# Two-layer transformer kernel: the first expert layer moved ahead of the dense layer, with its rows gathered during the dense layer

### What does this kernel compute?

```python
def reference(...):
    x = L0_attn_x
    xn = _layernorm(x)
    # windowed attention + linear attention, then a dense layer 128 -> 512 -> 128 (h @ W1, gelu, @ W2);
    # experts: router picks 2 of 8, each relu(x @ w1[e] + b1[e]) @ w2[e] + b2[e] with 256 hidden units
    x = x + _L0_attn_ref(xn, ...) + _L0_ffn_ref(xn, ...)
    xn = _layernorm(x)
    # recurrent mixer (decaying sum over the tokens, gated);
    # experts: 2 of 8, each gelu(x @ w1[e]) @ w2[e] with 512 hidden units
    x = x + _L1_attn_ref(xn, ...) + _L1_ffn_ref(xn, ...)
    return x
```

### What does the change do?

- The stages are reordered: first expert layer, then dense layer, then mixer.
- The tables of the first expert layer are made in the last period of the attention, in pieces between its other work (`tables_start` and the functions behind it), and so are the zeroed row ends (`clear_ends`). The first loads of the expert layer's rows (`moe_first`) are issued in the period that follows.
- The results of the first expert layer for groups 0 to 11 (MERGED = 12) are gathered by GpSimd during the dense layer into four buffers, and VectorE adds them to X behind the dense layer's own addition. Groups 12 to 15 are gathered in the mixer, two each in batches 0 and 5.
- The buffers for the copied expert weights are four instead of two in both expert layers, and GpSimd's waits are for the tile four before instead of two before.
- The table code of the second layer is the same apart from its place in memory, its order, and row numbers that GpSimd makes in the mixer's prologue.

```diff
         XTm = [carve(P) for _ in range(2)]
         HM = [carve(GC) for _ in range(2)]
-        WBU = [carve(GC) for _ in range(2)]
-        WBD = [carve(GC) for _ in range(2)]
+        WBU = [carve(GC) for _ in range(4)]
+        WBD = [carve(GC) for _ in range(4)]
...
+        def mlp_sp(sp):
             sp.dma_start(w_up[1], I["L1_ffn_w1"].rearrange("e d f -> d e f")).then_inc(S.ffnw[1], 16)
             sp.dma_start(w_dn[1].rearrange("p e (c d) -> p e c d", c=C1), I["L1_ffn_w2"].rearrange("e (c f) d -> f e c d", c=C1))\
                 .then_inc(S.ffnw[1], 16)
             with sp.Fori(1, N2) as b:
-                load(2 * b, 0)
-                load(2 * b + 1, 1)
+                mlp_load(sp, 2 * b, 0)
+                mlp_load(sp, 2 * b + 1, 1)
...
         def mlp_dve(dve):
...
+            for g in range(NG):
+                dve.wait_ge(S.fdown, g + 1 + START)
+                xg = X[:, g * GT:(g + 1) * GT, :]
+                V.tensor_tensor(xg, psO[g % 2][:, :, :], xg, ALU.add).then_inc(S.facc, 1)
+                for n in range(MERGED * g // NG, MERGED * (g + 1) // NG):
+                    dve.wait_ge(S.facc, n + 1 + START)
+                    combine(dve, 0, n, gathered(n), n % 4, n // 4 + 1)
+            dve.wait_ge(S.facc, NG + START)
...
         def moe_pool(pool, layer):
-            with pool.Fori(0, NT // 2) as k:
-                for s in range(2):
-                    i = 2 * k + s
-                    e = pool.value_load(tab[0:1, 1, bass.ds(i, 1)], min_val=0, max_val=EX - 1)
-                    pool.wait_ge(S.mup, first + i - 1 + START)
+            with pool.Fori(0, NT // 4) as k:
+                for s in range(4):
+                    i = 4 * k + s
+                    e = pool.value_load(TB[layer]["tab"][0:1, 1, bass.ds(i, 1)], min_val=0, max_val=EX - 1)
+                    pool.wait_ge(S.mup, first + i - 3 + START)
                     pool.sem_inc(S.waits_alone, 1)
-                    pool.wait_ge(S.mact, 2 * (first + i - 1) + START)
+                    pool.wait_ge(S.mact, 2 * (first + i - 3) + START)
...
+        def fetch(pool, n):
+            if n >= MERGED:
+                pool.wait_ge(S.fdown, NG + START)
+                pool.sem_inc(S.waits_alone, 1)
+            gather(pool, 0, n, gathered(n), n % 4, 8 * (n - (1 if n >= MERGED else 3)) + START)
+
+        def gather_pool(pool):
+            for q in range(2):
+                pool.wait_ge(S.ys[q], 16 * (NT // 4) + START)
+                pool.sem_inc(S.waits_alone, 1)
+            pool.wait_ge(S.ytab, 2 + START)
+            pool.sem_inc(S.waits_alone, 1)
+            for n in range(MERGED):
+                fetch(pool, n)
...
             def prologue():
-                for q in range(2):
-                    pool.wait_ge(S.ys[q], 16 * (NT // 4) + START)
-                    pool.sem_inc(S.waits_alone, 1)
-                pool.wait_ge(S.ytab, 1 + START)
-                pool.sem_inc(S.waits_alone, 1)
-                for n in range(2):
-                    fetch(n)
                 for n in range(2):
                     rstd_of(n)
-                    fetch(n + 2)
                 differences(0)
+                row_numbers(pool, 1)
 
             def batch(b, follows, more):
                 n = 2 * b
                 if more:
                     rstd_of(n + 2)
-                    if n + 4 < NG:
-                        fetch(n + 4)
                 cumulate(pool, 1, b, 29 * b + 25 + START)
...
                 gate(n, 0)
-                if n + 5 < NG:
-                    fetch(n + 5)
+                if b in (0, B - 3):
+                    late = MERGED + 2 * (b > 0)
+                    fetch(pool, late)
+                    fetch(pool, late + 1)
                 scatter(pool, 1, b, b % 2, lambda j: YN[b % 2][j // GT][:, j % GT, :])
                 gate(n + 1, 1)
...
         def sp_rest(sp):
+            mlp_first(sp)
+            moe_sp(sp, 0)
             mlp_sp(sp)
-            moe_sp(sp, 0)
+            moe_first(sp, 1)
             moe_sp(sp, 1)
             tail_sp(sp)
...
         def dve_rest(dve):
-            dve.wait_ge(S.tabi, 3 + START)
-            tables(dve, 0, psY)
+            moe_dve(dve, 0)
             mlp_dve(dve)
-            moe_dve(dve, 0)
             mixer_dve(dve)
...
+                        if g == NG - 1 and at == (2, 0):
+                            dve.wait_ge(S.tabi, 2 + START)
+                            tables_start(dve, 0, bank("z", 0), S.dfree)
+                        if g == NG - 1 and at == (2, 1):
+                            dve.wait_ge(S.dfree, dturn["z", 0] + 1 + START)
+                            tables_sizes(dve, 0)
+                        if g == NG - 1 and at >= (2, 1) and at <= (2, 7):
+                            tables_expert(dve, 0, q - 1)
+                        if g == NG - 1 and at == (3, 0):
+                            tables_end(dve, 0)
+                        if g == NG - 1 and at >= (3, 1):
+                            tables_rows(dve, 0, q)
```

More of the change, by code:

```diff
@@ L209, in build @@
         OT = carve(2, GC)
-        GB = [carve(2, GT, P) for _ in range(2)]
+        GB = [half_[:, i * 2 * GC:(i + 1) * 2 * GC].rearrange("p (k j f) -> p k j f", k=2, j=GT)
+              for half_, i in ((big[2], 0), (big[2], 1), (big[2], 2), (big[2], 3), (big[3], 2), (big[3], 3))]
         GL = [big[3][:, i * 2 * GC:(i + 1) * 2 * GC].rearrange("p (k j f) -> p k j f", k=2, j=GT) for i in range(4)]
@@ L216, in build, with tables_at @@
         HM = [carve(GC) for _ in range(2)]
-        WBU = [carve(GC) for _ in range(2)]
-        WBD = [carve(GC) for _ in range(2)]
+        WBU = [carve(GC) for _ in range(4)]
+        WBD = [carve(GC) for _ in range(4)]
         YB = [carve(2, P) for _ in range(2)]
[L220 to L232, removed]
+        def tables_at(place):
+            used[0] = place
+            a = {k: carve(NT) for k in ("i128", "eidf", "xoff", "ttmp")}
+            a["tab"] = carve(2 * NT).bitcast(I32).rearrange("p (a n) -> p a n", a=2)
+            a["ti"] = carve(EX).bitcast(I32)
+            a.update({k: carve(EX) for k in ("szf", "gap", "cend")})
+            a["last"] = carve(1)
+            a.update({k: carve(2, TILES) for k in ("yacc", "ytmp")})
+            a["ytab"] = carve(2 * TILES).bitcast(U32).rearrange("p (k t) -> p k t", k=2)
+            return a
+        TB = [tables_at(place) for place in (L + 4 + 12 * GC, used[0])]
+        MERGED = 3 * NG // 4
+        used[0] = ARENA - 2 * (TILES - GT * MERGED)
+        LATE = carve(2 * (TILES - GT * MERGED)).bitcast(U32).rearrange("p (k t) -> p k t", k=2)
         used[0] = L + 4 + 2 * GC
@@ L463, in mlp_sp @@
                 sp.sem_inc(S.waits_alone, 1)
[L465 to L471, removed]
+            mlp_load(sp, 0, 0)
+            mlp_load(sp, 1, 1)
+        def mlp_sp(sp):
             sp.dma_start(w_up[1], I["L1_ffn_w1"].rearrange("e d f -> d e f")).then_inc(S.ffnw[1], 16)
@@ L618, in totals, with tables_start @@
             pe.wait_ge(S.dest[layer], 4 * n + START)
-            T.matmul(bank[:, 0:EX], ones[:, :], cum[layer][:, tiles, :], start=True, stop=True).then_inc(S.total, 1)
-        TBL = 45
-        def tables(dve, layer, bank):
+            return T.matmul(bank[:, 0:EX], ones[:, :], cum[layer][:, tiles, :], start=True, stop=True)
+        TBL = 44
+        def tables_start(dve, layer, bank, read):
             V = nc.vector
[L626 to L635, removed]
+            a, at = TB[layer], START + layer * TBL
@@ L642, in tables @@
[L642 to L671, removed]
+            V.tensor_scalar(a["last"], bank[:, EX - 1:EX], 1.0, None, ALU.add).then_inc(S.tbl, 1)
+            V.scalar_tensor_tensor(out=a["ti"], in0=bank[:, 0:EX], scalar=float(P - 1), in1=ebase[:, :], op0=ALU.add, op1=ALU.subtract)\
+                .then_inc(read, 1)
+            V.tensor_copy(a["xoff"], a["i128"]).then_inc(S.tbl, 1)
@@ new lines, in tables_start, with tables_sizes @@
+            V.memset(a["eidf"], 0.0).then_inc(S.tbl, 1)
+        def tables_sizes(dve, layer):
+            V = nc.vector
+            a, at = TB[layer], START + layer * TBL + 3
+            V.tensor_scalar(a["ti"], a["ti"], 7, 7, ALU.logical_shift_right, ALU.logical_shift_left).then_inc(S.tbl, 1)
+            dve.wait_ge(S.tbl, at + 1)
+            V.tensor_copy(a["szf"], a["ti"]).then_inc(S.tbl, 1)
+            dve.wait_ge(S.tbl, at + 2)
+            V.tensor_tensor_scan(a["cend"], ones[:, 0:EX], a["szf"], 0.0, ALU.mult, ALU.add).then_inc(S.tbl, 1)
+            V.tensor_scalar(a["gap"], a["szf"], -1.0, float(REG), ALU.mult, ALU.add).then_inc(S.tbl, 1)
@@ new lines, in tables_expert @@
+        def tables_expert(dve, layer, e):
+            V = nc.vector
+            a, at = TB[layer], START + layer * TBL + 7 + 3 * e
+            dve.wait_ge(S.tbl, at)
+            V.tensor_scalar(a["ttmp"], a["i128"], a["cend"][:, e:e + 1], a["gap"][:, e:e + 1], ALU.is_ge, ALU.mult).then_inc(S.tbl, 1)
```

(61 more changed lines are left out.)

103 lines of the change are left out of this document (58 added, 45 removed).

### Where does the old version spend its time?

One profiled execution on the slowest core, in us unless ns is written; L12 is line 12 of the kernel. 1 busy time (PEld: TensorE's weight loads), 2 busy tenths in 40 slices (PEclk: granted clock), 3 DMA queues, 4 the chain that ended last, 5 costly groups with the idle time before them and its releaser, 6 DMA issues.

```text
span 2897.9 us, 63508 instructions
## 1 busy us (share of the span) xinstructions
PE 2113.1 (73%) x20590; PEld 1400.5 (48%) x20590; DVE 1322.0 (46%) x4043; ACT 936.4 (32%) x1696; POOL 1582.5 (55%) x2236
## 2 busy tenths in 40 slices
PE   2489899999999999999799767244444447999600
PEld 1245555555555555556467555222222226888500
DVE  2366667766667576666501222344444441222122
ACT  1134444434434343344332333111112113555300
POOL 5546656665556566664400445566655445555576
PEclk9568877887778696878899999655566558999855
DMA  2644445443445455432601222111111001111122
GB/s 45 100 67 76 78 75 88 80 83 70 78 75 88 68 86 88 75 71 49 196 26 29 73 74 74 39 32 33 30 29 29 22 25 55 56 57 57 51 78 78
DMA packets 174060, 187.28 MB, mean 65 GB/s; under 512 B 26507, under 2 KB 151958, under 8 KB 170774
## 3 DMA queue, kind: packets, MB, share of 16 engines
q1 hardware_dynamic: 156950, 149.77, 25.7%
q0 software_dynamic: 16896, 34.64, 5.1%
HBM read 110.39 MB, written 73.40 MB: 63 GB/s over the span
## 4 chain that ended last, share of the span: by engine, by line
PE 60%; POOL 15%; issue 10%; DVE 9%; DMA 3%; ACT 2%; SPq 0%; DVEq 0%; POOLq 0%; ACTq 0%
PE ring L755 8%; PE psA L2109 4%; POOL xs_d L601 4%; POOL big L817 4%; PE psA L763 4%; PE psL L763 3%; POOL arena L817 3%; PE psL L2120 3%; PE ring L2048 3%; PE ring L2076 3%; PE psL L2123 2%; PE ring L2188 2%; PE ring L490 2%; PE ring L2092 2%; PE ring L2068 2%
## 5 line engine op out<-in xcount | busy, mean ns | idle before, releaser
L1587 ACT ACTIVATE arena<-ring 128x512 f32<-128x512 f32 (+1 forms) x512 | 288.3, 570 | 607.0 <-PE psA L2109 487.7
L1824 DVE TENSOR_REDUCE arena<-ring 128x3 f32<-128x480 f32 (+1 forms) x368 | 223.4, 607 | 278.4 <-PE ring L2076 195.9
L715 POOL COPY arena<-big 128x258 f32 (+1 forms) x272 | 138.1, 508 | 335.3 <-ACT arena L782 209.3
L755 PE MATMUL ring<-arena 128*128 128x128 f32 x1632 | 249.1, 289 | 84.4 <-DVE arena L794 54.5
L1497 POOL TENSOR_SCALAR_AFFINE_SELECT arena<-arena 128x256 f32<-128x256 f32 x224 | 110.8, 495 | 351.0 <-ACT arena L1587 349.2
L755 PEld LDWEIGHTS ring<-arena 128*128 128x128 f32 x1632 | 204.7, 192 | 140.5 <-issue 66.2
L720 POOL COPY arena<-big 128x384 f32 (+1 forms) x272 | 152.5, 561 | 90.8 <-DVE arena L803 66.7
L1830 DVE TENSOR_TENSOR arena<-ring,tri 128x512 f32<-128x512 f32 x256 | 175.2, 684 | 54.6 <-PE ring L2092 54.4
L1128 PE MATMUL psT<-wsqT,arena 128*128 128x128 f32 x128 | 41.6, 419 | 212.5 <-POOL arena L890 212.5
L2109 PE MATMUL psA<-arena,VA 128*9 128x128 f32 x3840 | 184.2, 309 | 9.4 <-issue 8.8
L1841 DVE TENSOR_TENSOR arena<-arena,keep 128x512 f32<-128x512 f32 x224 | 174.1, 777 | 17.6 <-ACT arena L1587 17.5
(11 more groups left out here) (335 smaller groups left out, 5079.0 us busy)
## 6 DMA issues: line engine op xcount, KB each, us to landing
part_d<-arena SPq DMA_DIRECT2D x64, 384.0 KB, 3.3
big<-part_d SPq DMA_DIRECT2D x154, 128.0 KB
arena<-xs_d SPq DMA_DIRECT2D x272, 64.0 KB, 1.8
ys_d<-arena SPq DMA_DIRECT2D x136, 128.0 KB, 1.9
X<-part_d SPq DMA_DIRECT2D x70, 128.0 KB
big<-part_d SPq DMA_DIRECT2D x22, 384.0 KB
arena<-in_L_attn_x_dram SPq DMA_DIRECT2D x32, 256.0 KB, 15.1
big<-part_d SPq DMA_DIRECT2D x22, 256.0 KB
```

The lines of the kernel that those rows point to most:

```text
L755: m = T.matmul(ring[0][:, s, c * P:(c + 1) * P], WBU[s][:, c * P:(c + 1) * P], XTm[s], start=True, stop=True)
L1587: V.activation(PB[q % 4].rearrange("p a b c -> p (a b c)")[:, 0:n], src[:, 0:n], ACT.Exp, scale=RSQ)\
L1824: V.tensor_reduce(mmax[:, j, hs[0]:hs[-1] + 1], src.rearrange("p (h u) -> p h u", u=w), AX_X, ALU.max)\
```

### How long did it take before?

| what | value |
|---|---|
| time, median of 3 runs | 2927.26 us (2908.59 to 2932.03) |
| time of the profiled execution | 2899.57 us |
| span of the profiled execution | 2897.9 us |
| PE busy | 2113.1 us (73%) |
| PEld busy | 1400.5 us (48%) |
| DVE busy | 1322.0 us (46%) |
| ACT busy | 936.4 us (32%) |
| POOL busy | 1582.5 us (55%) |

### What was expected?

Each stage was taken to have its own bound. The terms 12 + 35 + 5 + 30 + 20 + 15 - 10 gave 107 us saved; the forecast was 2820 us, range 2765 to 2865 us.

### What happened to the run time?

Change in run time: -3.5%.

The changed kernel takes 2821.47 us (median of 4 runs, 2811.43 to 2847.53), the kernel before 2929.65 us (4 runs, 2908.59 to 2944.7). The ratio is 0.9649 with a 95% interval of 0.956 to 0.9739, so the change makes the kernel 3.5% faster, 108 us by the medians. The profiled executions lie nearer to each other: 2899.57 us before, 2817.73 us after, spans 2897.9 and 2815.9 us. The traces therefore explain 82.0 us; the difference between the two numbers is put down to the spread between executions. Some executions of one kernel run over 1.5% longer than its fastest, at a lower granted clock; the ratios leave them out, the medians and ranges do not.

What follows compares the result with a forecast made beforehand.

Steps and rivals of the forecast that it cites:

- 30 and 20 us for these: Mixer: 30 us from 32 gathers leaving the stretch ahead of it, 20 us net from gathers between the batches' gates.
- VectorE's additions: Mixer: VectorE's additions leave five batches, about 3 us each on the chain, 15 us saved.
- The 96 gathers put beside the dense layer: Dense layer: GpSimd is idle there, so 96 gathers fit unseen.
- this term 5 us: Second expert layer: four weight buffers save 5 us.
- 35 us from the same buffers: First expert layer: TensorE idles 0.53 us a tile, 71 us over 136; four buffers give back half, 35 us.
- GpSimd's own step per tile: First expert layer: GpSimd itself may bound the weight loop; with two other setbacks about 2935 us; no chance of its own.
- The stall of the dense layer: Between attention and dense layer: TensorE stands through an 11.7 us input load; 12 us saved, some may return beside weight loads.
- The cost in the attention: Attention's last period: tables and zeroed row ends now made there cost 10 us.

Runs made afterwards that it cites:

- the first four tiles apart: Changed kernel with the first four tiles of ScalarE's loop written out ahead of it in both expert layers, stores still on SyncE's queue; 2833.79 us (one run).

### Why was the prediction right, and where its steps were wrong?

The predicted time was 2820 us with a range of 2765 to 2865 us, and the measured 2821.47 us lies in it. Two large terms were wrong in opposite directions, so the nearness of the sum is partly luck.

**The main cause of the gain** lies in the mixer, which works in eight batches of two groups; in each batch GpSimd makes two gate multiplications, one for each group, with its scatters between them. The cause is that GpSimd's gathers of the first expert layer's results left the places of the mixer where other work stood waiting behind them in GpSimd's order, 59.6 us: 36.0 us ahead of the first gate (91.6 to 55.6 us) and 23.6 us in the batches (458.5 to 434.9 us). The prediction said 30 and 20 us for these, so the mechanism was right and the sizes nearly. For the batches a run shows it: with three of the four groups that were still gathered between two gates moved to places outside them, the time from the first batch's first gate to the last batch's fell further, from 434.9 to 406.8 us. The 36.0 us ahead of the first gate are read from the two traces alone. There VectorE had waited 14.3 us for the first gathered rows, then 6.2, 7.3 and 10.8 us for work of GpSimd that stood behind gathers, and TensorE's wait for its first input of the mixer fell from 25.9 to 7.1 us; VectorE's additions of four groups left the same stretch, and their part was not separated. The 96 gathers put beside the dense layer were free, as predicted: that stage took 160.7 us, 164.0 before.

**The second cause** is the four weight buffers in the second expert layer: 317.3 to 278.2 us. With two buffers put back alone it took 312.7 us, and the profiled execution 2855.74 us instead of 2817.73. The prediction gave this term 5 us and no reason for it; that mis-sized term is the step that failed, by 34 us. TensorE's share of busy time there, 95% before the change, looks like a layer with nothing to gain. But one matmul alone is recorded with 0.27 us, while 8 in a row take 1.06 us, so the next starts some 0.11 us after the last, and waits of one or two tenths of a microsecond vanish inside busy time. Weight loads filled 85% of the stretch before, 95% after, and 100% once ScalarE's table loads were gone as well, and the layer's time followed them. The Trainium skill, "Perfetto Trace Analysis", Identifying the Most-Contended Engine, says that matmul busy share is no good measure of how near TensorE is to its limit, and that LDWEIGHTS busy share, beside the share of peak arithmetic reached, is to be used instead. This trace agrees: 143 of 150 us of matmul time beside 127 us of weight loads was a layer with room.

**The first expert layer** was to give 35 us from the same buffers and gave 3.4 us (242.6 to 239.2). The step that failed was to take half of TensorE's gap of 0.53 us a tile as what the buffers give back, without asking whether a second bound stood just behind the first. The prediction did name one possible other bound, GpSimd's own step per tile; that was the wrong engine. It was SyncE, whose two loads and one store took 3.49 us for two tiles. With that store alone moved to ScalarE's queue the stage fell to 204.5 us; with the store moved and two buffers it was 247.1 us. So each bound hid the other, and only both changes together pay. The Trainium skill, "DMA: Bandwidth & Descriptors", Issuing engines are not separate DMA queues, says that starting DMAs from more engines saves only the time their sequencers need to initiate them, usually small beside the transfer. Here the trace agrees that this time is what is saved, but it was not small: with transfers of 64 and 128 KB it bounded the stage, and taking the store out of it gave 34.7 of 239.2 us.

**VectorE's additions** in the mixer were to give 15 us, as three microseconds on the chain in each of five batches, and gave nothing there. From a batch's second gate to the next first gate it took 35.7 us with them and 35.7 us without. The failed step was to take their presence in the trace between two events of the chain for a place on it.

**The stall of the dense layer** was to be saved for 12 us, with the warning that it may come back. The step mistook the length of a transfer for a wait: the load took 11.7 us, but TensorE stood only 2.9 us for it, and 6.5 us for the load ahead of it. After the change the first of these waits, the 6.5 us, was down to 0.5 us, the other grew to 6.7 us, and the stage gained 3.3 us.

**The cost in the attention** was put at 10 us for the tables and the zeroing. The last stretch, from one group's normalization to the next, grew by 16.0 us (24.4 to 40.4). The zeroing of the row ends is about 7.4 us of it: with the zeroing alone moved later the stretch took 33.0 us. The rest is argued to be the table pieces on VectorE. The trace has another 8.0 us ahead of that, in code that the change left almost alone (1388.0 and 1396.0 us at the same event); a kernel with the same attention reached that event at 1385.1 us, so this is spread and not a cost.

Summed up against the trace: 12 + 35 + 5 + 30 + 20 + 15 - 10 = 107 us were predicted, and the spans gave 3.3 (dense layer) + 3.4 (first expert layer) + 39.1 (second) + 36.0 + 23.6 (mixer) + 0.6 (rest of the mixer and the last gathers) - 16.0 - 8.0 (attention) = 82.0 us, beside 108 us between the medians.

### What carries over to other kernels?

Ask of a stage not only what bounds it but how far behind the next bound is: in the first expert layer four weight buffers instead of two gave 0.4 us while SyncE started the stores (239.6 to 239.2 us), stores started by ScalarE cost 7.5 us with two buffers (247.1 us), and both together gave 35.1 us (204.5 us). Ask of a transfer in the chain how long an engine stood for it, not how long it took: 2.9 us of 11.7. Judge TensorE's room by the busy share of its weight loads and the count of matmuls in a stretch, not by its matmul busy share. An engine that takes its work strictly in order can hold a side job for nothing in one place and at full price in another (8 gathers of GpSimd cost 10 us between the two gates of a batch, and nothing behind the second), so look between which two events of the chain it stands.

### What was not expected of the hardware?

The attention, almost the same code in all kernels up to its last period, is where executions differ. One event in it, the normalization at the start of the last stretch, lies at 1388.0 us before, at 1396.0 in the changed kernel, and between 1385.1 and 1431.7 us in the others. The mean granted clock of TensorE up to 1385 us was 0.79 in the kernel before (1388.0), 0.78 in the changed kernel (1396.0), 0.79 with the gathers moved (1385.1), 0.76 with the stores on ScalarE's queue (1419.3) and 0.75 with the first four tiles apart (1431.7). In the expert layers TensorE held the full clock (0.99 to 1.00 before and after the change), and those stages repeat within 3.3 us where their code is the same. The last stretch, in which TensorE stood idle longer after the change, was also granted less: its clock was 0.94 before (1388 to 1413 us), 0.77 with the zeroing in it (1396 to 1437 us) and 0.89 with the zeroing later (1391 to 1425 us).

A table load of ScalarE stood at the head of each pass of its loop though the function never changed in the layer, 34 times 1.28 us, and a first pass written out ahead of the loop left one.
